# Last quarter of a 3x3 convolution done as two pieces of 128 pixels instead of one of 256

## What was changed

The third piece, pixels 768 to 1023, becomes two pieces of 128 pixels, each with its own 27 tap matmuls, its own PSUM bank, its own zh and zl and its own four results. There are then 16 results in place of 12; results 8 and 9 run between the taps of the fourth piece, 10 and 11 after its taps, 12 to 15 last. The stores change with them: results 8 to 11 in one store of SyncE's queue, 12 and 13, and 14 and 15 in one each.

```diff
-    PIECES = [(0, HALF), (HALF, HALF // 2), (HALF + HALF // 2, HALF // 2)]
+    PIECES = [(0, HALF), (HALF, HALF // 2), (HALF + HALF // 2, HALF // 4), (HALF + 3 * HALF // 4, HALF // 4)]
     RESULTS = len(PIECES) * CT
-    LAST_WITHIN = {(1, 5): 0, (1, 8): 1, (2, 5): 4, (2, 8): 5}
-    LAST_AFTER = [(), (2, 3), range(6, RESULTS)]
+    LAST_WITHIN = {(1, 5): 0, (1, 8): 1, (2, 5): 4, (2, 8): 5, (3, 5): 8, (3, 8): 9}
+    LAST_AFTER = [(), (2, 3), (6, 7), range(10, RESULTS)]
     ADDED_BY_POOL = (6, 7)
-    STORED_BY_SYNC = [(0, 1), (1, 1), (2, 1), (3, 1), (4, 2), (8, 2), (10, 2)]
-    Z_LOW_AFTER = {1: 1, 5: 2}
+    STORED_BY_SYNC = [(0, 1), (1, 1), (2, 1), (3, 1), (4, 2), (8, 4), (12, 2), (14, 2)]
+    Z_LOW_AFTER = {1: 1, 5: 2, 9: 3}
...
-        y_bank, z_bank = [ob[:, 0, :], ob[:, 1, :]], [*st_bank[0:2], ring[:, 0, :]]
+        y_bank, z_bank = [ob[:, 0, :], ob[:, 1, :]], [*st_bank[0:2], ring[:, 0, :], ring[:, 1, :]]
```

## The computation

```python
# layer 0: attention over the 1024 pixels of an image (8 heads, one key and value head), residual
x = x + conv_attention(group_norm(x), query_proj, key_proj, value_proj, out_proj)
# layer 1: a 3x3 convolution whose weight is a product of three factors, residual
weight = einsum('pqhw,op,qi->oihw', core_tensor, last_factor, first_factor)   # 512 <- 128 <- 128 <- 512
x = x + conv3x3(group_norm(x), weight) + bias          # x: (8, 512, 32, 32), float32
```

## Where the time went without the edit

| | |
|---|---|
| measured, median of 3 runs | 297.04 us (296.75 to 297.11) |
| the profiled execution's own time | 295.92 us |
| its span, first to last instruction, slowest core | 294.1 us |
| TensorE busy | 280.0 us (95%) |
| VectorE / ScalarE / GpSimd busy | 217.0 / 170.9 / 134.4 us |
| mean granted TensorE clock, slowest core | 0.982 |
| one weight load of 128x128, mean duration in the profile | 0.19 us |
| last instruction of the convolution's taps, start | 286.4 us on |

### One profiled run, no edit

How to read it: one execution, slowest core, us unless ns; L and a number is a source line. 1 busy time by engine, 2 the same in 40 slices (tenths; PEclk the granted TensorE clock), 3 DMA queues, 4 the chain that set the end, 5 groups by cost and what they waited for, 6 DMA issues and landing times.

```text
span 294.1 us, 3671 instructions; the slowest of 8 cores (290.5 to 294.1 us)
## 1 busy us (share of the span) xinstructions
PE 280.0 (95%) x1225; PEld 229.0 (78%) x1225; DVE 217.0 (74%) x359; ACT 170.9 (58%) x208; POOL 134.4 (46%) x122
## 2 busy tenths in 40 slices
PE   7699999999999999899989989999999999989994
PEld 5577867878887788788878878888888788767894
DVE  1788899897957868985987798689666949585053
ACT  1485576777767667685766767575454885124001
POOL 5394367674435445442835453372324596031001
PEclk9759999999999999999999999999999999999999
DMA  6980220033131005013210500231000010000034
GB/s 173 300 285 0 48 63 0 3 90 43 14 98 30 18 3 124 5 17 78 49 20 2 125 1 21 52 74 18 2 1 18 1 21 1 0 0 2 0 143 145
DMA packets 14371, 15.35 MB, mean 52 GB/s; under 512 B 7952, under 2 KB 8976, under 8 KB 14224
## 3 DMA queue, kind: packets, MB, share of 16 engines
q1 hardware_dynamic: 14080, 14.85, 20.6%
q10 hardware_dynamic: 272, 0.26, 0.3%
HBM read 7.41 MB, written 2.13 MB: 32 GB/s over the span
## 4 chain that ended last, share of the span: by engine, by line
PE 80%; DVE 11%; DMA 4%; issue 3%; ACT 1%; SPq 0%; DVEq 0%; ACTq 0%
PE ring L746 9%; PE ob L783 8%; PE st L757 8%; PE ob L779 8%; PE st L764 8%; PE ob L780 8%; PE ring L277 4%; PE ring L278 4%; PE ring L279 4%; DVE pl L1015 4%; DMA x<-x 3%; DVE nmax L1090 3%; PE st L277 1%; PE st L1000 1%; DMA sumt<-osum 1%
## 5 line engine op out<-in xcount | busy, mean ns | idle before, releaser
L492 POOL TENSOR_TENSOR pl<-pf,ph 128x512 fp32r<-128x512 f32 x64 | 86.5, 1351 | 104.2 <-ACT ph L622 103.9
L1090 DVE TENSOR_REDUCE nmax<-ring 128x1 f32<-128x512 f32 x120 | 80.1, 682 | 17.8 <-PE ring L746 16.7
L622 ACT ACTIVATE ph<-st 128x1024 fp32r<-128x1024 f32 x64 | 65.7, 1027 | 41.7 <-PE ob L783 41.7
L619 ACT ACTIVATE pf<-st 128x1024 f32<-128x1024 f32 x64 | 65.8, 1028 | 16.6 <-PE st L764 12.6
L1015 DVE TENSOR_TENSOR pl<-pf,ph 128x512 fp32r<-128x512 f32 x64 | 62.3, 975 | 0.9 <-ACT ph L622 0.5
L746 PE MATMUL ring<-ka,qa 128*128 128x512 f32 x120 | 49.0, 411 | 3.8 <-DVE nmax L1090 3.8
L757 PE MATMUL st<-qa,ka 128*128 128x512 f32 x128 | 51.0, 399 | 0.0
L764 PE MATMUL st<-qb,kb 65*128 65x512 f32 x128 | 50.9, 397 | 0.0
L783 PE MATMUL ob<-pl,v 128*128 128x512 f32 x128 | 50.4, 394 | 0.5 <-DVE pl L1015 0.5
L779 PE MATMUL ob<-ph,v 128*128 128x512 f32 x128 | 50.6, 395 | 0.0
L780 PE MATMUL ob<-ph,v 128*128 128x512 f32 x128 | 50.2, 392 | 0.0
(11 more groups left out here) (198 smaller groups left out, 378.5 us busy)
## 6 DMA issues: line engine op xcount, KB each, us to landing
qa<-qs SPq DMA_DIRECT2D x28, 128.0 KB, 2.3
x<-x SPq DMA_DIRECT2D x4, 512.0 KB, 7.3
qb<-qs SPq DMA_DIRECT2D x14, 128.0 KB, 2.4
rbc<-bounce SPq DMA_DIRECT2D x14, 128.0 KB, 3.2
out<-x SPq DMA_DIRECT2D x7, 256.0 KB, 2.2
wo_raw<-out_w SPq DMA_DIRECT2D x1, 1024.0 KB, 15.6
pf<-query_w SPq DMA_DIRECT2D x1, 768.0 KB, 12.9
core_raw<-core_w SPq DMA_DIRECT2D x1, 576.0 KB, 13.4
```

What stands on the lines that cost most here:

```text
L492: pool.tensor_tensor(pl[:, g % 2, cols], pf[:, g % 2, cols], ph[:, g % 2, cols].bitcast(F32), ALU.subtract).then_inc(low_pool, 1)
L619: act.activation(pf[:, g % 2, :], scores, ACT.Exp).then_inc(exp_full, 1)
L622: act.activation(ph[:, g % 2, :], scores, ACT.Exp).then_inc(exp_hi, 1)
L1090: dve.tensor_reduce(nmax2[:, t, j:j + 1], ring_bank(item), AX.X, ALU.max, negate=True).then_inc(max_read, 1)
```

## Forecast, written ahead of the run

The prediction took TensorE to bound the convolution, its matmuls back to back until the last z. It added 4.0 and 0.7 us ahead of that and took off 1.1 us: +3.6 us, 300.6 us, range 298.7 to 303.0.

## Measured

Slower: a run takes 1.4% more time than it did.

The kernel with the change takes 300.80 us (median of 4 runs, 300.56 to 301.67) against 296.89 us before (a fourth run of the old kernel is counted in here); the ratio is 1.0138 (95% interval 1.0099 to 1.0177), so it is slower by about 4 us.

What follows compares the result with a forecast made beforehand.

Steps and rivals of the forecast that it cites:

- main step: Convolution taps: a weight load per matmul costs 0.115 to 0.12 us, so matmuls of 128 columns stay at 0.12 us.
- the price ahead of the last z: TensorE before the last z: 33 more matmuls, 4.0 us, and six of results 6 and 7, 0.7 us.
- the 1.1 us given back: Kernel end: copies of z shrink 0.25 us together, last adds give about 0.3 us, last store about 0.5 us.
- The way to no loss: Taps: 128 columns take 0.062 us, costing no more in sum; time stays near 297.0 us; within 0.2% given 0.05.

## Looking back

### Why the prediction was right

The prediction was 300.6 us, slower by 3.6 us; measured were 300.8 us, slower by 3.9 us between medians. Its main step was right, and two of its terms were off in opposite directions.

**The main cause** is the weight load of the taps. Every matmul here loads a weight tile of its own, and at the full clock the loads of 128 columns came no closer than 0.11 us. A tap of 256 pixel columns takes 0.124 us and just hides it; a tap of 128 pixel columns takes 0.112 us instead of half of 0.124. So cutting 256 pixels in two does not halve a tap, it buys 27 more loads. TensorE's way from the first tap of the third piece to the last z (the finished sum of the last piece's taps) grew from 4.06 to 8.08 us; 2.61 of these 4.02 us are the taps (6.67 us with the taps alone cut), 1.41 the twelve matmuls of results 6 to 9 that now stand ahead of the last z. With the taps alone cut in two the kernel was 1.10% slower (0.46 to 1.74%), with last factor, results and stores alone cut in two 0.19% (−0.05 to 0.43%). With weight tiles of 64 columns under the same number of 128-pixel taps a tap fell to 0.065 us and the kernel came some 2.6 us closer to the old time; that run halves the output channels too, and no run parts these from the load. The prediction had read the floor off eight matmuls of one column each in the old trace, 0.95 us for eight with loads 0.115 us apart, before any narrow tap had run; that reading held. The Trainium skill's page "TensorE: Matmul & The Clock Gate", section "LDWEIGHTS (loading the stationary operand)", gives a load as columns divided by 1.2 in nanoseconds, by which an estimate for 128 columns is 107 ns; the 112 ns measured here at the full clock agree within 5%. Section "Back-to-back issue gap" of the same page of the Trainium skill gives about 81 ns for a matmul of 128 columns in a stream of loads and matmuls, which these float32r taps, at 112 ns, did not reach; the measurement decides.

**Too large: the price ahead of the last z.** The prediction added 33 matmuls at 0.12 us and the six of results 6 and 7, 4.7 us. Measured were 8.08 − 4.06 = 4.02 us. The miss lies in the taps, 2.61 us against 27 × 0.12 = 3.2; the twelve last-factor matmuls took the 1.4 us forecast. A narrow tap costs 0.112 us, not 0.12, and the first half's taps, which the prediction left at the old price, became a little cheaper too: the third piece took 288.08 − 284.42 = 3.66 us to its z, where the wide one took 4.06.

**Not had: the 1.1 us given back.** The prediction expected the shorter copies of z, the shorter adds and the smaller last store to return 1.1 us behind the last z. Nothing came back: from the last z to the end the old kernel took 6.43 us, the new one 6.70 us. The failed step was to count no wait behind the last z, as if the fill of that gap were sure. Results 10 and 11 were to run while z is copied, but they reuse the PSUM banks of results 6 and 7, and in ScalarE's program these banks are emptied after the last z, so TensorE stood 0.73 us, and the 256 KB of results 6 and 7 still left among the last stores, 2.18 us behind the last z. With ScalarE emptying the banks first, nothing else changed, the same stretch took 4.78 us and the kernel was 0.86% slower than the old one (0.46 to 1.26%) instead of the 1.4 and 1.6% measured for the change. The give-back is thus real and larger than forecast, 6.43 − 4.78 = 1.65 us: 0.6 us up to the last add, as forecast for copies and adds, and 1.04 us in the last stores, where 0.5 was forecast. In the change as it is, the new wait and the bunched stores took all of it, and on some cores the lower clock up to 1 us more. With half the weight columns and the early copies together the kernel was back at the old time, ratio 1.0003 (0.9966 to 1.0040).

**The way to no loss** that the prediction named, taps of 0.062 us each, is what weight tiles of 64 columns and early copies together show: taps of 0.065 us, and the time near the old one, as it said. It needed the early copies as well; with the half tiles alone, and the bank wait left in, 0.50% remained.

That the sum came so close is luck: 0.7 us too much in one term and 1.4 us too little in the other (0.27 us more in the trace, where 1.1 us less was forecast) partly cancelled: 3.6 us forecast, 4.3 us in the two traces, 3.9 us between the medians. What is less sure is the split of the loss in measured time, since the intervals are over 1 us wide; the split above is by the stretches of single traces, and the runs agree with it.

### What to carry to other kernels

Where each matmul brings its own weight tile, as here, the load can be the floor of a matmul's price: read it from the narrowest matmuls in the trace before cutting pieces smaller, and cut only down to the width that still hides it. Ask too which other matmuls the cut moves ahead of the last piece's result. A smaller last piece shortens copies, adds and stores behind it, but only if what is to fill the gap has a free buffer: follow each reused bank to the engine that empties it, and to that engine's place in its own order. An expected gain behind the last matmul should be checked against the stores too: results that come sooner only queue if a late store stands beside them.

### What the runs showed of the hardware

TensorE's granted clock fell to its lower level, 1.2 GHz, within the convolution, which the old kernel never showed: there, the last twelve matmuls of all eight cores ran at full clock. In the changed kernel it fell while matmuls still ran on seven of eight cores in one execution and on six of eight in another, each time after some 8 us of matmuls paced by their loads and then the wait of 0.73 us; the matmuls and their loads both went from 0.11 to 0.21 us apart. It did not fall on any core before the last matmul where the same 8 us had no wait behind them (banks emptied first), nor where the same wait followed 5.7 us of this stretch with taps at 0.065 us (weight tiles of 64 columns). So it caught matmuls only where both came together. But the line is not sharp: the fall came 0.7 to 3.8 us behind the last z in the changed kernel, 2.7 to 6.0 us with the banks emptied first and 3.2 to 6.2 us with the half tiles, there on one core only 0.2 us after the last matmul. That is one execution of each remedy; which of the two weighs more was not tried. TensorE counts as busy for 8.08 of these 8.10 us, so such a stretch doesn't show in the busy share.

What the lower clock costs depends on how early it falls: on the slowest core of the first execution, where it fell 1.65 us behind the last z, it put the last add 1.07 us later but the end only 0.23 us, as the stores ended the kernel either way; on three cores, where it fell 0.7 to 1.1 us behind the last z, the end came up to 1 us later (7.3 to 7.5 us behind the last z, where 6.4 to 6.5 is the time at full clock).
